# Eight finished tiles parked in DRAM, and four weight groups cast into their places on chip

### What is the reference?

```python
x = x + layernorm(causal_mean(layernorm(x)))         # x2: mean of all rows up to t
x3 = layernorm(x)
h = gelu(concat(x3, slot_mean) @ w1 + b1)
logits = (h @ w2 + b2) / (abs(tau) + 0.1)
alpha = softmax over the top 8 of 64 slots           # 4096 x 64
si = (alpha.T @ x3) / alpha.sum(rows)                # 64 x 1024
gi = si @ Wih.T + bih ; gh = slot_init @ Whh.T + bhh
S_new = GRU gates r, z, n of gi and gh
q, k, v = S_new @ wq, S_new @ wk, S_new @ wv
y = layernorm(S_new + softmax(q k / 16) @ v)
slot_values = y @ wvp + bvp
out = (alpha @ slot_values) @ wo + bo                # done as alpha @ (slot_values @ wo + bo)
x = x + layernorm(out)
```

### What was edited?

`wbf`, the weight copies in DRAM, is gone, and with it the seven casts to it and their seven fetches. Four pairs of tiles of x2 (tiles 0 to 7) are written to `x2` in DRAM in the first stage, after both tiles of the pair are made. Their four places in `sb_x`, each 1 MB, hold groups 3 to 6, which are cast into them in the first stage. Group 7 takes the place in `x1b`, groups 8 to 10 those in `msl`, and 11 and 12 the first two in `wsl`, after groups 0 and 1. All 13 groups are now cast in the transfer by GpSimd's queue. When group 12 has landed and groups 3 to 6 have been used, SyncE's queue brings the four pairs back. The last stage takes tiles 8 to 31 first and 0 to 7 at the end.

```diff
--- before.py
+++ after.py
@@ -26,9 +26,8 @@
 NX3 = 8
 GC = 4
 NW = 3
-NC = 1
+NSP = 4
 NMID = 3
-NSL = NW + NC + NMID
 NCHUNK = 52
 NG = NCHUNK // GC
 
@@ -120,7 +119,7 @@
     spk_d = din("slotP", [P, H])
     whh_d = din("whh", [3, 2, GC, P, D])
     wmid_d = din("wmid", [NG, GC, P, D])
-    wbf_d = nc.dram_tensor("wbf", [NG, GC, P, D], BF16, kind="Internal").ap()
+    x2_d = nc.dram_tensor("x2", [2 * NSP * P, D], F32, kind="Internal").ap()
     rows_d = din("rows", [NROW, H])
     bqk_d = din("bqk", [P, 4])
     cmat_d = din("c_mat", [P, 4 * P], BF16)
@@ -130,6 +129,7 @@
 
     x_r = x_d.rearrange("(j p) c -> p j c", p=P)
     out_r = out_d.rearrange("(j p) c -> p j c", p=P)
+    x2_r = x2_d.rearrange("(j p) c -> p j c", p=P)
 
     def row(ap, n, parts):
         return ap.rearrange("(o j) -> o j", o=1).broadcast_to((parts, n))
@@ -525,13 +525,18 @@
                      hidden_b=hidden_b, gelu_a=gelu_a, gelu_b=gelu_b, logits=logits, top=top, shift=shift,
                      exps=exps, weigh=weigh)
         WHH_AT = {0: 1, 2: 2}
-        CAST_AT = {7: (4,), 8: (5,), 11: (6,), 12: (7,), 13: (8,), 14: (10,), 15: (11,)}
-        kcast = {}
+        SPILL_AT = {4: 0, 5: 1, 6: 2, 7: 3}
+        LOAD_AT = {6: (2,), 7: (3,), 8: (4,), 9: (5,), 10: (0, 1), 12: (6,)}
+        kspill = {}
         GATE_AT = {5: 0, 7: 1, 9: 2}
 
+        def pair(p):
+            return sb_x[:, 2 * p * D:2 * (p + 1) * D]
+
         def slot(g):
-            w = g % NSL
-            ten, k = (wsl, w) if w < NW else (x1b, 0) if w == NW else (msl, w - NW - NC)
+            if NW <= g < NW + NSP:
+                return pair(g - NW).bitcast(BF16)
+            ten, k = ((wsl, g) if g < NW else (x1b, 0) if g == 7 else (msl, g - 8) if g < 11 else (wsl, g - 11))
             return ten[:, k * GC * D:(k + 1) * GC * D]
 
         def busy(n, bank, *need):
@@ -556,16 +561,19 @@
                 kit = tau_row()
             if i in WHH_AT:
                 load_whh(WHH_AT[i])
-            if i == 6:
-                tw[2] = group("wm", slot(2), wmid_d[2])
-
-            for g in CAST_AT.get(i, ()):
-                kcast[g] = gdma("cast", wbf_d[g].rearrange("k p c -> p k c"), wmid_d[g].rearrange("k p c -> p k c"))
-            if i == 10:
-                for g in range(2):
-                    tw[g] = group("wm", slot(g), wmid_d[g], tt["slots"])
+
+            if i in SPILL_AT:
+                p = SPILL_AT[i]
+                kspill[p] = SP.dma(sem("x2"), lambda e, p=p: e.dma_start(
+                    out=x2_r[:, 2 * p:2 * p + 2, :], in_=pair(p).rearrange("p (j c) -> p j c", c=D)),
+                    kx2[2 * p], kx2[2 * p + 1])
+            for g in LOAD_AT.get(i, ()):
+                p = g - NW
+                free = ((kspill[p], kv[2 * p + 1], kx3[2 * p + 1]) if p >= 0 else
+                        (tt["slots"],) if g < 2 else ())
+                tw[g] = group("wm", slot(g), wmid_d[g], *free)
             if i == NP:
-                tw[NW] = group("wm", slot(NW), wmid_d[NW], kC[NT - 1])
+                tw[7] = group("wm", slot(7), wmid_d[7], kC[NT - 1])
             if i == NP + 2:
                 weight_sum(range(0, NT - 4))
             if i == NP + 3:
@@ -614,7 +622,7 @@
         snT = svd[:, H:D]
         vb = siT
         svT = x1b[:, 4 * D:5 * D]
-        svf = wsl[:, 4 * D:6 * D].bitcast(F32)
+        svf = wsl[:, 8 * D:10 * D].bitcast(F32)
         qd = sbm("qd", [P, 2 * P], BF16)
         kTs = sbm("kTs", [P, 2 * NS], BF16)
         bqk = sbm("bqk_s", [P, 4])
@@ -638,25 +646,8 @@
         def wch(c):
             return slot(c // GC)[:, (c % GC) * D:(c % GC + 1) * D]
 
-        def fetch(g):
-            free = ((kuse[GC * (g - NSL) + GC - 1],) if g >= NSL else
-                    (last_h,) if g == NW + NC else (last_h, last_l, last_sqx) if g == NW + NC + 1 else after_ab)
-            if g in kcast:
-                tw[g] = SP.dma(sem("w"), lambda e: e.dma_start(
-                    out=slot(g).rearrange("p (k c) -> p k c", c=D), in_=wbf_d[g].rearrange("k p c -> p k c")),
-                    kcast[g], *free)
-            else:
-                tw[g] = group("w", slot(g), wmid_d[g], *free)
-
-        for g in range(NW + NC, NSL):
-            fetch(g)
-        stream = iter(range(NSL, NG))
-
-        def feed(n):
-            for _ in range(n):
-                g = next(stream, None)
-                if g is not None:
-                    fetch(g)
+        for g, free in ((8, (last_h,)), (9, (last_h, last_l, last_sqx)), (10, after_ab)):
+            tw[g] = group("w", slot(g), wmid_d[g], *free)
 
         kspk = SP.dma(sem("spk"), lambda e: e.dma_start(out=spk[:], in_=spk_d), *after_ab)
         kps = SP.dma(sem("ps"), lambda e: e.dma_start(out=c_ps[:], in_=cps_d), *after_ab)
@@ -853,32 +840,39 @@
         ksvd = DV.put(lambda v: v.tensor_scalar(svd[:], svf, sm[:, 12:13], None, op0=OP.add), t)
 
 
+
+        kback = {}
+        for p in range(NSP):
+            k = SP.dma(sem("back"), lambda e, p=p: e.dma_start(
+                out=pair(p).rearrange("p (j c) -> p j c", c=D), in_=x2_r[:, 2 * p:2 * p + 2, :]),
+                kspill[p], kuse[GC * (NW + p) + GC - 1], tw[12])
+            kback[2 * p] = kback[2 * p + 1] = k
         kP, kf = {}, {}
         sout = []
-        for j in range(NT + 1):
-            if j < NT:
-                R = RR[j % 4]
-                r = (j % 2) * NS
-                for h in range(2):
-                    fn = lambda e, h=h, R=R, r=r, j=j: e.matmul(
-                        R[:, h * H:(h + 1) * H], aT[r:r + NS, (j // 2) * P:(j // 2 + 1) * P],
-                        svd[r:r + NS, h * H:(h + 1) * H], start=True, stop=True)
-                    if h == 0:
-                        PE.quiet(fn, ksvd, kaT[j // 8], kf.get(j - 4))
-                    else:
-                        kP[j] = PE.put(fn)
-                junk2 = svT
-                t = AC.put(lambda a, R=R, j=j: a.activation(junk2, R[:], AF.Square, scale=1.0 / 32.0,
-                                                            accum_out=sq[:, j:j + 1]),
-                           kP[j], tt["junk"] if j else ks2v)
-                tt["junk"] = t
-                t = PO.put(lambda g, j=j: g.tensor_scalar(s2[:, j:j + 1], sq[:, j:j + 1], EPS, 1.0,
-                                                          op0=OP.add, op1=OP.mult), t)
-                ks2[j] = PO.put(lambda g, j=j: g.tensor_tensor(s2[:, j:j + 1], s2[:, j:j + 1], half[:, 0:1],
-                                                               op=OP.pow), t)
-                kf[j] = DV.put(lambda v, R=R, j=j: v.scalar_tensor_tensor(
-                    xs(j), R[:], s2[:, j:j + 1], xs(j), op0=OP.mult, op1=OP.add), ks2[j])
-                sout.append(SP.dma(sem("out"), lambda s, j=j: s.dma_start(out=out_r[:, j, :], in_=xs(j)), kf[j]))
+        turns = list(range(2 * NSP, NT)) + list(range(2 * NSP))
+        for u, j in enumerate(turns):
+            R = RR[u % 4]
+            r = (j % 2) * NS
+            for h in range(2):
+                fn = lambda e, h=h, R=R, r=r, j=j: e.matmul(
+                    R[:, h * H:(h + 1) * H], aT[r:r + NS, (j // 2) * P:(j // 2 + 1) * P],
+                    svd[r:r + NS, h * H:(h + 1) * H], start=True, stop=True)
+                if h == 0:
+                    PE.quiet(fn, ksvd, kaT[j // 8], kf.get(turns[u - 4]) if u >= 4 else None)
+                else:
+                    kP[j] = PE.put(fn)
+            junk2 = svT
+            t = AC.put(lambda a, R=R, j=j: a.activation(junk2, R[:], AF.Square, scale=1.0 / 32.0,
+                                                        accum_out=sq[:, j:j + 1]),
+                       kP[j], tt["junk"] if u else ks2v)
+            tt["junk"] = t
+            t = PO.put(lambda g, j=j: g.tensor_scalar(s2[:, j:j + 1], sq[:, j:j + 1], EPS, 1.0,
+                                                      op0=OP.add, op1=OP.mult), t)
+            ks2[j] = PO.put(lambda g, j=j: g.tensor_tensor(s2[:, j:j + 1], s2[:, j:j + 1], half[:, 0:1],
+                                                           op=OP.pow), t)
+            kf[j] = DV.put(lambda v, R=R, j=j: v.scalar_tensor_tensor(
+                xs(j), R[:], s2[:, j:j + 1], xs(j), op0=OP.mult, op1=OP.add), ks2[j], kback.get(j))
+            sout.append(SP.dma(sem("out"), lambda s, j=j: s.dma_start(out=out_r[:, j, :], in_=xs(j)), kf[j]))
         SP.wait(*sout)
         em.close()
 
...
```

More of the change, by code:

```diff
@@ L693, in _build @@
         kr = proj(G_R, siT, 0, ksiT, None, kLe[NP - 1])
-        feed(2)
+        for g in (11, 12):
+            tw[g] = group("w", slot(g), wmid_d[g], kuse[GC * (g - 11) + GC - 1])
         pr = gh[:, 0:H]
@@ L769, in _build @@
         kqk = kuse[27]
-        feed(1)
         alpha_t(2)
```

### What did one profiled run look like?

The page is one execution under the profiler, slowest core; times in us unless marked ns, Lnnn a source line. Parts: engine busy times, 40 slices in busy tenths (PEclk is TensorE's granted clock), DMA queues, the critical chain, the costliest instruction groups (busy, mean ns, idle before and its releaser), DMA issues.

```text
span 321.3 us, 5703 instructions; the slowest of 8 cores (304.6 to 321.3 us)
## 1 busy us (share of the span) xinstructions
PE 222.9 (69%) x1784; PEld 130.0 (40%) x1806; DVE 204.0 (63%) x358; ACT 178.3 (55%) x332; POOL 165.4 (51%) x236
## 2 busy tenths in 40 slices
PE   0024566985897997968959988995608975888600
PEld 0001224763674774755747778742303321111000
DVE  0447949799889787798893766344302316999930
ACT  0025461886495896894886987323101027999800
POOL 3464894795676886997777773000000004566500
PEclk9999697999798999997988999999965995555555
DMA  6999999999999999899999999799996002999996
GB/s 157 305 225 180 211 233 243 226 260 233 256 251 201 194 206 171 108 154 148 101 116 110 114 106 114 181 246 250 187 213 220 1 0 119 361 336 345 342 349 242
DMA packets 25312, 64.38 MB, mean 200 GB/s; under 512 B 1942, under 2 KB 2454, under 8 KB 25282
## 3 DMA queue, kind: packets, MB, share of 16 engines
q0 software_dynamic: 11376, 22.22, 50.8%
q1 hardware_dynamic: 13104, 41.23, 40.1%
q10 hardware_dynamic: 802, 0.57, 0.7%
HBM read 69.45 MB, written 24.12 MB: 291 GB/s over the span
## 4 chain that ended last, share of the span: by engine, by line
PE 29%; DVE 22%; ACT 15%; DMA 11%; issue 11%; POOL 6%; DVEq 1%; ACTq 0%; POOLq 0%; SPq 0%
ACT x1b L871 9%; PE R L374 8%; DMA wsl<-wbf 8%; DMA sT<-slotT 3%; DVE bn L288 3%; DVE bn L289 3%; PE R L540 3%; POOL x1b L305 3%; DVE sb_x L339 2%; DVE sb_x L879 2%; PE R L458 2%; DVE db L447 2%; PE R L319 2%; PE R L358 2%; PE R L682 2%
## 5 line engine op out<-in xcount | busy, mean ns | idle before, releaser
L374 PE MATMUL R<-xT,w1a_s 128*128 128x256 bf16 x512 | 66.4, 277 | 0.0
L328 ACT ACTIVATE junk<-R 128x1024 bf16<-128x1024 f32 x32 | 32.6, 1020 | 38.1 <-PE R L324 37.9
L374 PEld LDWEIGHTS R<-xT,w1a_s 128*128 128x128 bf16 x512 | 49.8, 100 | 9.4 <-issue 0.4
L351 POOL TENSOR_SCALAR x3b_s<-sb_x,nm,vr 128x1024 bf16<-128x1024 f32 x32 | 39.2, 1224 | 19.3 <-PE R L458 6.9
L339 DVE SCALAR_TENSOR_TENSOR sb_x<-R,sqs,sb_x 128x1024 f32<-128x1024 f32 x32 | 40.9, 1277 | 10.9 <-POOL sqs L336 10.9
L879 DVE SCALAR_TENSOR_TENSOR sb_x<-R,sqs,sb_x 128x1024 f32<-128x1024 f32 x32 | 38.9, 1284 | 3.3 <-POOL sqs L877 3.3
L305 POOL TENSOR_SCALAR x1b<-sb_x,nm,r 128x1024 bf16<-128x1024 f32 x32 | 39.2, 1228 | 2.8 <-POOL r L299 2.0
L863 PE MATMUL R<-svd,aT 64*128 64x512 bf16 x64 | 29.8, 594 | 11.3 <-DVE sb_x L879 8.7
L343 ACT ACTIVATE junk<-sb_x,nm 128x1024 bf16<-128x1024 f32 x32 | 36.4, 1138 | 0.0
L871 ACT ACTIVATE x1b<-R 128x1024 bf16<-128x1024 f32 x32 | 32.8, 1024 | 5.3 <-PE R L863 2.0
L322 PE MATMUL R<-x1b,cmat 128*128 128x512 bf16 x32 | 14.0, 438 | 27.9 <-POOL x1b L305 27.9
(11 more groups left out here) (152 smaller groups left out, 356.2 us busy)
## 6 DMA issues: line engine op xcount, KB each, us to landing
out<-sb_x SPq DMA_DIRECT2D x32, 512.0 KB, 9.3
sb_x<-x SPq DMA_DIRECT2D x15, 1024.0 KB, 23.5
wbf<-wmid POOLq DMA_DIRECT2D x7, 1024.0 KB, 25.5
sb_x<-whh POOLq DMA_DIRECT2D x4, 1024.0 KB, 55.0
wsl<-wmid POOLq DMA_DIRECT2D x4, 1024.0 KB, 22.7
msl<-wbf SPq DMA_DIRECT2D x4, 1024.0 KB, 9.4
wsl<-whh POOLq DMA_DIRECT2D x2, 1024.0 KB, 66.3
wsl<-wbf SPq DMA_DIRECT2D x2, 1024.0 KB, 20.8
```

Source lines behind the costliest of these rows:

```text
L328: kq[j] = AC.put(lambda a: a.activation(junk[:], RR[j % 2][:], AF.Square, scale=1.0 / 32.0, accum_out=sq[:, j:j + 1]), kC[j], tt.get("junk"))
L351: kx3[j] = PO.put(lambda g: g.tensor_scalar(x3s(j), xs(j), nm[:, j:j + 1], r3[:, j:j + 1], op0=OP.add, op1=OP.mult), t, kx2[j], ksi.get(j ...
L374: PE.quiet(lambda e, jc=jc, dc=dc, ob=ob, q=q: e.matmul(ob, w1a[:, dc * H + jc * P:dc * H + (jc + 1) * P], xT[:, (8 * (i % 2) + dc) * 2 * ...
```

### How long did it take before?

| | before |
|---|---|
| time, median of 3 runs (range) | 323.95 us (321.87 to 324.37) |
| the profiled execution's own time | 322.88 us |
| span of its slowest core, core 4 | 321.3 us |
| spans of all cores | 304.6 to 321.3 us |
| mean granted TensorE clock, core 4 | 0.855 |
| TensorE, VectorE, ScalarE, GpSimd busy | 222.9, 204.0, 178.3, 165.4 us |
| moved by DMA | 64.38 MB, mean 200 GB/s |

### What did the forecast say?

It took group 8's weight transfer to set the end of the middle stage and stores to limit the last. 324 - 8.2 + 1 + 1 gave about 318 us, less 3 us for clock and slowest core: 315 us, range 305 to 324.

### Faster or slower?

The edit saved 3.2% of the run time.

The kernel takes 313.13 us after the change (median of 4 runs, 311.94 to 314.97), against 324.16 us before (median of 4). The ratio is 0.9679, with a 95% interval of 0.9605 to 0.9752: 3.2% faster. The profiled execution took 311.94 us, and the span of its slowest core, core 2, is 310.4 us; the cores span 305.3 to 310.4 us, where they spanned 304.6 to 321.3 us.

What follows compares the result with a forecast made beforehand.

Steps and rivals of the forecast that it cites:

- The main term of the sum: Middle stage, second half of the wv product: TensorE's 8.2 us wait for group 8 goes, as that group gets its own place.
- The casts in a row: Groups 8 to 12, from the end of the first stage: about 7.4 us each, landing between 213 and 243 us, up to 250.
- The rival in which wo waits until 259 us: Middle stage: five casts land late, and 12 us of tile return falls among the stores; about 328 us; slower by over 1%: 0.14.
- The 1 us set aside for a new wait for weights: Middle stage, wvp (wanted near 247 us) and wo (near 251 us): little of the wait returns, 1 us added.
- The return of the tiles: After group 12, before the last stage's stores: 4 MB back at 345 GB/s in about 12 us, costing 1 us.
- The clock and the slowest core: Around the group 8 stall: TensorE's clock had fallen and the slowest core had the worst stall; 3 us more off.
- The copies: DRAM traffic: 7 MB written and 7 MB read make room for 4 MB out and 4 MB back; no term in the sum.
- Parking: First stage: the tiles go out where no transfer ends a wait on the chain; no cost in the sum.

### Why was the prediction right?

The time was forecast at 315 us (305 to 324) and is 313.13 us; faster by over 1% had a chance of 0.68. The main term of the sum held, but most of its reason did not: that the number came out so near is in part luck.

**The main cause.** In the kernel before, TensorE stood idle for 8.2 us on the slowest core, for group 8, the second of the two groups of the wv product. It took 25.8 us to land, because the engines still had other transfers to move: their share was 0.99 to 1.04 from 100 to 196 us, and the middle stage fetched groups 4 to 7 ahead of group 8 on the same queue, with two groups behind it and two casts on the other queue. With only the three fetches of groups 4 to 6 left out of the kernel before, and group 8 started as late as ever, it landed in 9.9 us, its wait was gone, and the time fell from 326.68 to 311.34 us. That is more than the 8.2 us; what else went is not shown. The change has the same effect: groups 3 to 6 lie on chip when the middle stage begins, no core waits for weights there, and the wv product takes 1.6 us in place of 7.7 us in the median.

**The stall and what was said of its reason.** The prediction put 8.2 us on group 8's own place, which lets it start at about 205 us and not at 214.6 us. The 8.2 us are right: on the slowest core before, the wv product went from 10.5 to 1.5 us. The reason was mostly wrong. With the kernel after changed so that group 8 again starts only when group 1 has been used, the time is 314.33 us and the longest wait for it 1.7 us. A late start hurts much only with much ahead of it. The Trainium skill, page "DMA: Bandwidth & Descriptors", section "Queues, rings and completion order", says that each engine goes round between the queues that have work for it, packet by packet. The trace agrees: from 60 to 100 us, with both queues at work in the kernel before, the packets of GpSimd's queue took 55.0% of the engines' time and those of SyncE's queue 49.0%. How much of the 25.8 us was due to the two casts on the other queue is not shown, as no run took them alone away.

**The casts in a row.** They were forecast at 7.4 us each, 213 to 243 us. On core 2 groups 8 to 12 were issued from 204.4 to 214.5 us; the first took 11.1 us to land and the last 29.7 us, so that it lay ready at about 244 us. The rival in which wo waits until 259 us did not come; wo started at 249.55 us. The 1 us set aside for a new wait for weights was not needed.

**The return of the tiles.** It was given 12 us of moving and 1 us of cost. On core 4 the four transfers were issued from 241.9 us and took 11.5 us each in the median, and the first store was issued at 258.8 us, so they were back before. The last stage takes 54.8 us in the median and took 54.0 us, so nothing of size was paid or gained there. A return that comes later can cost, though nothing else was held fixed there: with the seven copies made as well, it was issued only 9 to 10 us ahead of the first store, and the last stage took 59.8 us. The stores run at 339 to 352 GB/s, by which 32 tiles of 0.52 MB take about 49 us of the 54.8 us (an estimate). The Trainium skill, page "HBM Reference", section "Specifications (TRN2)", gives about 358 GB/s for a core when both cores of a pair are at work, and the trace, a little below it with all cores at work, agrees.

**The clock and the slowest core.** The prediction set aside 3 us, for a clock that had fallen around the stall and for a slowest core that had the worst stall. That was the right size. After the idle 8.2 us the granted clock was 0.50, the lower of the two levels, and ten matmuls took 3.99 us that take 2.32 us at the full clock. The stretch from wv to the last stage went from 23.8 to 21.1 us on the core that had been slowest, 2.7 us. In the median it was 0.9 us. The loss does not go by the length of the wait: before, a core that waited 3.2 us for group 8 took 24.2 us for the stretch, and one that waited 6.7 us took 21.7 us. With 20 matmuls put into the wait of the kernel before, two of the three cores that still waited behind them took 21.0 us and the third, with a wait of 3.3 us, 23.7 us.

**The copies.** The prediction counted 7 MB written and 7 MB read against 4 MB out and 4 MB back, and put nothing down for the difference, as no transfer ended a wait in the first stage. The count was right: DRAM traffic fell by 6.3 MB, and the two queues' packets took 18 us less of the engines' time. In the first profiles this showed as a first stage 1.8 us shorter in the median, and as less of a backlog when the middle stage begins. What the backlog costs depends on the run. In one execution of another set of runs the slowest core of the unchanged kernel waited already for group 3, which landed 40.2 us after its issue and kept TensorE idle for 15.6 us; in the first profile it took 18.2 us and nobody waited. In that set, with three of the copies left out of the kernel before, the time fell from 331.31 to 318.13 us, though group 8 still kept TensorE waiting for 3.8 to 6.5 us. So part of the gain can lie in the copies and not in the 8.2 us, and the prediction had no term for it. The seven copies put back into the kernel after, beside the casts into the chip, took it to 355.25 us: 22 MB more of DRAM traffic (each copy reads 2 MB of float32 and writes 1 MB) and 70 us more of engine time.

**Parking was not free of waits.** The tiles were said to go out where no transfer matters. The four transfers took 43.5 us to land in the median, in the midst of the loads of x. On all eight cores GpSimd waited for such a transfer before it could issue the cast of a group into the place, for 2.6 to 8.6 us in all, and on seven of them the chain that ended last runs through it. The first stage still came out shorter than before.

What stays open: how much of the 11 us would be left with the copies gone and the places as before, what in a wait decides how long the clock stays low, and why 20 filling matmuls made the kernel before 1.2% slower.

### What carries over to other kernels?

Where one transfer ends a wait, ask what stands ahead of it and beside it in the queues before asking why it starts late: with three other transfers taken away its wait was gone though it started as late as before, and with the late start alone put back only 1.7 us of it returned. Casts are to be weighed by what they read and write together: a copy that writes 1 MB of bfloat16 in DRAM moved 3 MB here, and then costs 3.2 us for 1 MB like any other transfer (3.1 us). Finished data that is only needed at the end can be sent out to make room. Parking 1 MB of it costs 2 MB of traffic, and a copy costs as much beyond the cast itself (1 MB written, 1 MB fetched); the change moves less because it parks four places and made seven copies, and the traffic falls where no weights are waited for. When all queues are full, the wait that a profile shows is only the one that came up in that run.

### What was not expected of the hardware?

- The casts from DRAM to DRAM held the DMA engines at a share near 1 with only 110 to 128 GB/s counted, a third of the 345 GB/s of the stores at the end. With the float32 that they read, which the HBM row of the page counts and the GB/s row does not, the two rates are about the same.
- TensorE's clock stayed low longer on a core that had waited 3.2 us (ten matmuls in 4.34 us) than on one that had waited 8.2 us (3.99 us), and on one that had waited 6.7 us the same ten took 2.32 us.
- The same kernel, unchanged, took 324.16, 326.68 and 331.31 us in three sets of runs, and its critical wait moved from group 8 (8.2 us) to group 3 (15.6 us).
- A transfer of 256 KB took 2.7 us with the queues nearly empty, 9.0 us in the kernel before and 22.6 us on one core of the run with the filling matmuls.
